# Batches of 1024 tokens for the experts, in tiles of 128 rows at one tile per step, and the stages behind them at other steps

## The diff under test

The first mixture takes its tokens by 1024, the two parts of a batch row together, in tiles of 128 rows. That is 23 tiles a batch and 92 in all. Gate and up get a PSUM bank each, in place of sharing one of two banks that alternate; the wait for the gate and that for the up part are separate. The 23 tiles of a batch are made in 23 consecutive steps, one a step, from step 43 behind the start of the scan of the batch's second part. The token buffer holds both parts, the slots and tiles are worked out once a batch, and weights are loaded once a tile. The attention starts 93 steps behind the start of the scan of its part in place of 65, the second mixture 115 in place of 87; for the last part both come five steps sooner. All in all 257 steps are made in place of 229. The last mixture is untouched.

```diff
-    TR = 80
-    NTL = (2 * H + E * (TR - 1)) // TR
-    NP = NTL // 2
-    TG, OG = 5, 4
-    MAXT = -(-H // TR)
-    W1R, W2R, BCR, UR = 4, 8, 6, 4
-    assert NTL % 20 == 0 and NTL % W2R in (0, 4) and NTL % W1R == 0
+    TR = P
+    NTL = (2 * T + E * (TR - 1)) // TR
+    GRP = 4
+    NG = -(-NTL // GRP)
+    MAXT = -(-T // TR)
+    W1R, W2R, AR, BCR, UR = 4, 2 * GRP, GRP + 1, 6, 4
+    assert PARTS == 2 and W1R == GRP
 
     SCAN0 = 15
-    D_F, D_E, D_C, D_G = 18, 29, 65, 87
-    PAIR0 = 10
-    PAIR_AT = [PAIR0 + p * 8 // 5 for p in range(NP)]
-    LOAD_AT = [PAIR_AT[p - 2] + 1 - (N if p < 2 else 0) for p in range(NP)]
+    D_F, D_E, D_C, D_G = 18, 29, 93, 115
+    TILE0 = 14
+    TILE_AT = [TILE0 + p for p in range(NTL)]
+    LOAD_AT = [TILE_AT[p - W1R] + 1 - (2 * N if p < W1R else 0) for p in range(NTL)]
+    TOKENS_AT = [TILE_AT[GRP * g] for g in range(NG)]
+    OUTS_AT = [TILE_AT[min(GRP * g + GRP, NTL) - 1] + 2 for g in range(NG)]
+    GATHER_AT = [OUTS_AT[NG - 1] + 4, OUTS_AT[NG - 1] + 10]
+    SOONER = 5
...
-        xn_f = sb("xn_f", [P, NT, D])
-        x1nT = sb("x1nT", [P, H])
+        xn_f = sb("xn_f", [P, PARTS, NT, D])
...
-        act_s = sb("act_s", [IC, 8, NJ * TR])
+        act_s = sb("act_s", [IC, AR, NJ * TR])
         sg = sb("sg", [IC, 2, NJ * TR])
-        xg = sb("xg", [TR, 2, TG, D])
-        xgT = sb("xgT", [P, 2, TG * TR])
-        yo = sb("yo", [TR, 2, OG, D])
+        xg = sb("xg", [TR, 2, GRP, D])
+        xgT = sb("xgT", [P, 2, GRP * TR])
+        yo = sb("yo", [TR, 2, GRP, D])
...
         def parts_at(t, begin):
-            return [(b, t - scan_at(b) - begin) for b in range(NB)]
+            sooner = SOONER if begin >= D_C else 0
+            return [(b, t - scan_at(b) - begin + (sooner if b == NB - 1 else 0)) for b in range(NB)]
+        def batches_at(t, begin):
+            return [(i, t - scan_at(PARTS * i + PARTS - 1) - begin) for i in range(BATCH)]
...
-            for b, k in parts_at(t, D_E):
-                for g in range(NTL // TG):
-                    if k == PAIR_AT[TG * g // 2] - 2:
-                        first.append((f"xg{g}", b))
-                for g in range(NTL // OG):
-                    if k == PAIR_AT[2 * g + 1] + 2:
-                        first.append((f"o{g}", b))
+            for i, k in batches_at(t, D_E):
+                first += [(f"xg{g}", i) for g in range(NG) if k == TOKENS_AT[g] - 2]
+                first += [(f"o{g}", i) for g in range(NG) if k == OUTS_AT[g]]
...
+            def load_weights(i, p_):
+                j = i * NTL + p_
+                if p_ == 0:
+                    sp.wait_ge(emap_ready, i + 1)
                 if j >= W1R:
                     sp.wait_ge(gu_done, j - W1R + 1)
                 if j >= W2R:
-                    g = j // OG - W2R // OG
-                    n = side_no[f"o{g % (NTL // OG)}", g // (NTL // OG)]
-                    sp.wait_ge(side_filled[n % 2], n // 2 + 1)
-                e = sp.value_load(emap[0:1, b % 2, i:i + 1], min_val=0, max_val=E - 1)
+                    wait_outputs_of(sp, j - W2R)
...
+                if 0 <= k < PARTS * NT:
+                    part, tt = k // NT, k % NT
                     if k == 0:
-                        pool.wait_ge(slot_ready, b + 1)
-                        pool.wait_ge(xn_ready["ffn"], b + 1)
-                        if b < 2:
-                            pool.wait_ge(xs_zeroed, 32)
+                        pool.wait_ge(slot_ready, i + 1)
+                        pool.wait_ge(xn_ready["ffn"], PARTS * i + PARTS)
+                        if i < 2:
+                            pool.wait_ge(xs_zeroed, 4 * 16)
                         else:
-                            for g in (NTL // TG - 2, NTL // TG - 1):
-                                pool.wait_ge(xg_loaded[g % 2], loaded_groups(b - 2, g))
+                            wait_last_two(pool, xg_loaded, i - 2)
                     for c in range(2):
                         G.indirect_dma_start(
-                            out=xs_dram[b % 2],
-                            out_offset=bass.IndirectOffsetOnAxis(ap=slot[:, b % 4, c, k:k + 1], axis=0),
-                            in_=xn_f[:, k, :], in_offset=None, bounds_check=NTL * TR - 1, oob_is_err=False)\
-                            .then_inc(xs_scattered[b % 2], 16)
-                k -= PAIR_AT[NP - 1] + 6
-                if 0 <= k < NT:
-                    if k == 0:
-                        for g in (NTL // OG - 2, NTL // OG - 1):
-                            j = b * (NTL // OG) + g
-                            pool.wait_ge(yo_stored[j % 2], j // 2 * 16 + 16)
+                            out=xs_dram[i % 2],
+                            out_offset=bass.IndirectOffsetOnAxis(ap=slot[:, i % 2, part, c, tt:tt + 1], axis=0),
+                            in_=xn_f[:, part, tt, :], in_offset=None, bounds_check=NTL * TR - 1, oob_is_err=False)\
+                            .then_inc(xs_scattered[i % 2], 16)
...
-        def gate_of(j):
-            return ps[0:IC, 4 + j % 2, 0:NJ * TR]
-
-        def up_of(j):
-            return ps[0:IC, 4 + j % 2, NJ * TR:2 * NJ * TR]
+        gate, up = ps[0:IC, 4, 0:NJ * TR], ps[0:IC, 5, 0:NJ * TR]
...
+            def experts_silu(i, k):
+                if k in TILE_AT:
+                    j = i * NTL + TILE_AT.index(k)
+                    act.wait_ge(gate_done, j + 1)
+                    if j >= 2:
+                        act.wait_ge(act_ready, j - 1)
+                    tables(SILU_TANH)
+                    S.activation(sg[:, j % 2, :], gate, ACT.Silu).then_inc(silu_ready, 1)
...
-            def gate_up(b, k):
-                if k not in PAIR_AT:
+            def gate_up(i, k):
+                if k not in TILE_AT:
                     return
-                for i in (2 * PAIR_AT.index(k), 2 * PAIR_AT.index(k) + 1):
-                    j = b * NTL + i
-                    pe.wait_ge(w_loaded[j % W2R], (j // W2R + 1) * 32)
-                    if i % TG == 0 or i == 2 * PAIR_AT.index(k):
-                        after_read(pe, f"xg{i // TG}", b)
-                    if i == 0:
-                        pe.wait_ge(sel_ready, b + 1)
-                        pe.wait_ge(bias_split, 10)
-                    if j >= 2:
-                        pe.wait_ge(act_ready, j - 1)
-                    which = sel[:, b % 2, i:i + 1].to_broadcast([BK, TR])
-                    tokens = xgT[:, (b * (NTL // TG) + i // TG) % 2, i % TG * TR:(i % TG + 1) * TR]
-                    for part, bank in ((1, gate_of(j)), (0, up_of(j))):
-                        for jj in range(NJ):
-                            at = part * I + jj * IC
-                            o_ = bank[:, jj * TR:(jj + 1) * TR]
-                            mm(o_, w1_s[:, j % W1R, at:at + IC], tokens, start=True, stop=False)
-                            last = mm(o_, bias_s[:, at:at + IC], which, start=False, stop=True)
-                    last.then_inc(gu_done, 1)
+                p_ = TILE_AT.index(k)
+                g = p_ // GRP
+                j = i * NTL + p_
+                pe.wait_ge(w_loaded[j % W2R], (j // W2R + 1) * 32)
+                if p_ % GRP == 0:
+                    after_read(pe, f"xg{g}", i)
+                if p_ == 0:
+                    pe.wait_ge(sel_ready, i + 1)
+                    pe.wait_ge(bias_split, 10)
+                which = sel[:, i % 2, p_:p_ + 1].to_broadcast([BK, TR])
+                tokens = xgT[:, (i * NG + g) % 2, p_ % GRP * TR:(p_ % GRP + 1) * TR]
+                for part, bank, free, made in ((1, gate, silu_ready, gate_done), (0, up, act_ready, gu_done)):
+                    if j:
+                        pe.wait_ge(free, j)
+                    for jj in range(NJ):
+                        at = part * I + jj * IC
+                        o_ = bank[:, jj * TR:(jj + 1) * TR]
+                        mm(o_, w1_s[:, j % W1R, at:at + IC], tokens, start=True, stop=False)
+                        last = mm(o_, bias_s[:, at:at + IC], which, start=False, stop=True)
+                    last.then_inc(made, 1)
...
+                    for m, p_ in enumerate(group(int(name[1:]))):
+                        j = b * NTL + p_
                         pe.wait_ge(act_ready, j + 1)
-                        o_ = bank[0:TR, m * D:(m + 1) * D]
+                        o_ = bank[:, m * D:(m + 1) * D]
                         for jj in range(NJ):
-                            mm(o_, act_s[:, j % 8, jj * TR:(jj + 1) * TR], w2_s[:, j % W2R, jj, :], start=(jj == 0),
+                            mm(o_, act_s[:, j % AR, jj * TR:(jj + 1) * TR], w2_s[:, j % W2R, jj, :], start=(jj == 0),
                                stop=False)
-                        last = mm(o_, sel[:, b % 2, i:i + 1].to_broadcast([BK, TR]), bias_s[:, I2:I2 + D], start=False,
+                        last = mm(o_, sel[:, b % 2, p_:p_ + 1].to_broadcast([BK, TR]), bias_s[:, I2:I2 + D], start=False,
...
+                    ranks_of_pairs(b, part)
```

(166 more changed lines are left out.)

92 lines of the change are left out of this document (37 added, 55 removed).

## What the kernel has to compute

```python
x = x + _L0_attn_ref(_layernorm(x), ...)   # selective scan, 256 channels, 16 states
x = x + _L0_ffn_ref(_layernorm(x), ...)    # the stage that is changed
x = x + _L1_attn_ref(_layernorm(x), ...)
x = x + _L1_ffn_ref(_layernorm(x), ...)

def _L0_ffn_ref(hidden_states, router_w, W1, b1, W2, b2):
    route = x @ router_w                       # x: 4096 x 128, 8 experts
    w, sel = jax.lax.top_k(route, 2)
    w = jax.nn.softmax(w, axis=-1)
    cw = jnp.zeros((T, E)).at[jnp.arange(T)[:, None], sel].add(w)
    for e in range(E):
        h = x @ W1[e] + b1[e]                  # 128 -> 2 * 336
        a, g = jnp.split(h, 2, axis=-1)
        out = out + cw[:, e:e + 1] * ((a * jax.nn.silu(g)) @ W2[e] + b2[e])
```

## Where the time went without the edit

| | |
|---|---|
| time, median of 3 | 1296.07 us (1294.04 to 1296.35) |
| the profiled execution | 1291.4 us, its span 1289.6 us |
| TensorE busy | 1002.2 us (78%), 5792 matmul instructions |
| VectorE busy | 908.5 us (70%) |
| ScalarE busy | 645.2 us (50%), of which 173 table loads 222.0 us |
| GpSimd busy | 759.4 us (59%) |
| mean granted clock of TensorE | 0.838 of full speed |

### Its profile

How to read it: one execution, slowest core, us unless ns; L and a number is a source line. 1 busy time by engine, 2 the same in 40 slices (tenths; PEclk the granted TensorE clock), 3 DMA queues, 4 the chain that set the end, 5 groups by cost and what they waited for, 6 DMA issues and landing times. The chain is left out here.

```text
span 1289.6 us, 19515 instructions
## 1 busy us (share of the span) xinstructions
PE 1002.2 (78%) x5792; PEld 705.4 (55%) x5792; DVE 908.5 (70%) x1987; ACT 645.2 (50%) x1061; POOL 759.4 (59%) x615
## 2 busy tenths in 40 slices
PE   5386874897997789779987899689869699884355
PEld 2132321565765567556765656467648588872245
DVE  2588989968866875789678969789974354456611
ACT  1465372475666456645763467447433445343322
POOL 2799778858667866776467556856761151324224
PEclk8687785997999899879977899779887789895568
DMA  7435333766677485746554675656633966741011
GB/s 216 131 87 146 98 94 92 195 176 181 176 218 200 124 214 138 198 138 179 150 144 132 156 211 161 166 142 182 185 94 91 280 172 187 183 132 27 17 48 41
DMA packets 171433, 190.38 MB, mean 148 GB/s; under 512 B 18837, under 2 KB 113486, under 8 KB 171200
## 3 DMA queue, kind: packets, MB, share of 16 engines
q1 hardware_dynamic: 164368, 174.98, 50.5%
q0 software_dynamic: 6960, 14.14, 3.6%
HBM read 169.97 MB, written 22.40 MB: 149 GB/s over the span
## 5 line engine op out<-in xcount | busy, mean ns | idle before, releaser
L545 POOL TENSOR_TENSOR ring<-chan,ring 128x512 f32<-128x512 f32 x256 | 362.3, 1430 | 199.8 <-DVE ring L1137 172.4
L890 PE MATMUL ps<-ring,consts_s 128*128 128x512 f32 x512 | 305.6, 720 | 104.1 <-POOL ring L557 74.4
L911 PE MATMUL ps<-xgT,w_s 128*112 128x80 f32 x1920 | 294.6, 295 | 38.2 <-DVE act_s L1254 21.9
L911 PEld LDWEIGHTS ps<-xgT,w_s 128*112 128x112 f32 x1920 | 288.0, 195 | 64.2 <-issue 43.0
L661 ACT ACT_TABLE_LOAD x173 | 222.0, 1283 | 154.7 <-PE ps L912 71.2
L685 ACT ACTIVATE ps<-chan,neg_a 128x512 f32<-128x512 f32 x256 | 174.6, 688 | 193.9 <-DVE ring L1137 191.0
L890 PEld LDWEIGHTS ps<-ring,consts_s 128*128 128x128 f32 x512 | 103.0, 223 | 223.9 <-issue 171.7
L1137 DVE TENSOR_TENSOR_SCAN ring<-ps,carry,ring 128x512 f32<-128x512 f32 x128 | 161.0, 1274 | 66.3 <-ACT ps L685 34.9
L912 PE MATMUL ps<-sel,bias_s 72*112 72x80 bf16 x960 | 202.1, 211 | 0.0
L1137 DVE TENSOR_TENSOR_SCAN ring<-ps,ring 128x512 f32<-128x512 f32 x128 | 153.3, 1214 | 65.9 <-ACT ps L685 40.7
L557 POOL TENSOR_TENSOR ring<-ring 128x512 f32<-128x512 f32 x128 | 167.4, 1308 | 27.9 <-PE ps L890 27.7
(11 more groups left out here) (240 smaller groups left out, 1229.5 us busy)
## 6 DMA issues: line engine op xcount, KB each, us to landing
ring<-bc_scratch SPq DMA_DIRECT2D x128, 512.0 KB, 6.2
w_s<-in_w SPq DMA_DIRECT2D x160, 336.0 KB, 4.6
w_s<-in_w SPq DMA_DIRECT2D x160, 168.0 KB, 5.5
xg<-token_scratch SPq DMA_DIRECT2D x32, 200.0 KB, 6.3
expert_scratch<-yo SPq DMA_DIRECT2D x40, 160.0 KB, 5.7
dispatch_scratch<-ring POOLq DMA_DIRECT2D x1, 2064.0 KB
chan<-dispatch_scratch SPq DMA_DIRECT2D x8, 258.0 KB, 2.8
res<-in_x SPq DMA_DIRECT2D x8, 256.0 KB, 12.9
```

The source lines that it names most:

```text
L545: G.tensor_tensor(bx[:, g % UR, :], dtu[:, b % 2, h, :], bc[:, m % BCR, 0, :], ALU.mult)\
L890: mm(yacc[:, h, :], ident, hc[:, g % UR, :], start=False, stop=(n == N - 1)).then_inc(acc_done, 1)
L911: mm(o_, w1_s[:, j % W1R, at:at + IC], tokens, start=True, stop=False)
```

## Expected

It took TensorE as nearest to full, its expert bursts stretching the step together with VectorE's other stages. 1296 - 110 (scans sooner) + 65 (60 longer tail, 5 table loads) = 1251, given as 1248 us, range 1195 to 1305.

## Measured

The edit saved 4.7% of the run time.

The changed kernel takes 1233.78 us (median of four, 1228.53 to 1234.49), 0.9534 of the kernel before, whose median of four is here 1295.05 us, with a 95% interval of 0.948 to 0.9588. Its profiled execution took 1228.53 us, the span 1226.5 us. The forecast was 1248 us, so the gain came out at some 61 us in place of 48.

What follows compares the result with a forecast made beforehand.

Steps and rivals of the forecast that it cites:

- The price of a tile: Experts on TensorE: slice at most 0.29 us at 128 rows, tile about 2.5 us for 2.3; about 160 us less.
- The scans' end: Scan stretch: TensorE's expert work and nearly two parts of later stages leave; it ends 80 to 160 us sooner, say 110.
- Behind the scans: After the last scan: 23 more steps and nearly two parts of attention there cost about 60 us.
- The last 3 us of the forecast: End of the sum: the terms gave 1251 us, the forecast said 1248 us.
- The table loads: Silu in 23 of 32 steps adds some 40 loads, 51 us on a half-idle engine; counted as 5 us.
- The rival: VectorE's chain and exponentials hold the steady step near 7.7 us; gain 35, tail costs 70, 1330 us; slower 0.17.

Runs made afterwards that it cites:

- the middle kernel: The kernel before with attention, second mixture and experts' tiles all moved later, old 80-row tiles in pairs kept; 1334.32 us, ratio 1.0271.

## Review

### Why the prediction was right, and in which steps it was not

**The main cause.** The change makes the experts' TensorE work cheaper and at the same time moves work behind the scans. Moved without the larger tiles (attention, second mixture and the experts' tiles all as late as in the change), the kernel took 1334 us, 1.0271 of the kernel before or 35 us more. With batches of 1024 tokens in tiles of 128 rows on top it takes 1234 us, 0.9534 of it. The difference of the two ratios is 95 us. Some 7 us of the 95 and of the 35 are a later first scan, which only the middle kernel has (55.3 us, 48.9 before and 48.7 in the change). The new form is thus worth 88 to 95 us, and its placement costs 28 to 35. TensorE's busy time falls from 1020 to 877 us between those two. With every float32 matmul of gate and up made twice in the changed kernel, which puts 92 us of busy time back and leaves the other engines' work as it is, the time rose to 1285 us, by ratio 49 us more. So TensorE's time for the experts is the largest part of the gain: 49 us are shown. At that rate, 0.53 us for each of busy time, the 143 us of busy time saved would be about 76 us, an estimate.

**The price of a tile: nearly right.** The prediction allowed 0.29 us for a slice of 112 outputs at 128 rows, after 0.26 at 80, from a row on 128x128 instructions, and 2.5 us for a tile with its output. Measured: 0.32 us and 2.70 us. A slice at 60% more rows costs 20% more; its two float32 weight loads take 0.28 us in either kernel. The bound of 0.29 us, worked out from 9.7 us for 80 instructions and called "at most", was too low. The saving at full clock was 373 - 248 = 125 us in place of 140.

**The scans' end: right in size, only partly in its reason.** Forecast 110 us sooner, measured 958.5 to 847.9, or 110.6. The prediction put this down to TensorE's relief together with two parts of attention and routing that leave. In the runs 43 of it come with the later stages moved alone, another 27 with the experts' tiles put later, and 40 with the new form. As the scans of the middle kernel began 7 us late, the last two are better read as 34 and 33. The new form's part holds at least the 24 that went away when TensorE's time was put back. The two reasons of the prediction are there, but the work that merely moved weighs more than the work that was saved. Luck had a part in the number. The forecast took 780 us as VectorE's busy time up to the end of the scans, took 60 to 70 off and divided by a busy share of 0.82 to 0.89. But 780 us is the sum up to 1000 us; up to 958.5 it is 758. From there the same working gives a scan stretch 107 to 185 us shorter. Measured, VectorE fell by 55 us to 703 and was busy 0.83 of the stretch, at the low end of that share.

**Behind the scans: the step that was wrong, by luck without effect.** The prediction gave back 60 us there for 23 more steps and two parts of attention, and booked no gain from cheaper tiles in that stretch; measured was 47.5 us. There are large terms of opposite sign in it. Moving the stages alone cost 48 us, putting the experts' tiles later another 67, and the new form took 67 off again. 32 us came back when TensorE's time was put back. This stretch, where TensorE is busy in over 90% of the first 212 us with the old tiles in the same place, is where cheap tiles pay most: 67 us, against 33 to 40 in the longer scan stretch. Its three lines, from the kernel with the old tiles and all stages late, behind the end of its scans:

```profile
888.00:1000.00 112.00, 101.91 (x832) 92.40 (x830) 58.89 (x224) 51.49 (x91) 37.52 (x36) 0.86 0.70 199
1000.00:1100.00 100.00, 91.72 (x759) 87.60 (x758) 42.92 (x158) 42.17 (x79) 17.11 (x16) 0.83 0.64 175
1100.00:1200.00 100.00, 80.49 (x571) 72.26 (x569) 39.35 (x162) 40.80 (x72) 26.90 (x26) 0.75 0.43 118
```

TensorE (the first figure behind the length) is busy 102 of 112, 92 of 100 and 80 of 100 us, VectorE (the third) 59, 43 and 39. That the two errors of the prediction, no gain and no price for later experts, nearly cancel is why its sum held, and that is luck: it weighed neither. The last 3 us of the forecast, from a sum of 1251 us to 1248, had no reason.

**The table loads: wrong in number, small in effect.** Forecast were some 40 more, 51 us on ScalarE; there are 181 in place of 173, and 143 in place of 140 up to the last scan. The prediction's own count of steps does not give 40. Silu in 23 of 32 steps and not in 10 of 16 is 92 steps in place of 80, and 12 more steps with two exchanges each are 24 loads. A table is exchanged back for the scan only where an exponential of the scan follows. 50 of the 92 silus end before the last scan, against 56 pairs before, so in the scan stretch the larger tiles bring no more of them. Whence the 3 more loads there come was not followed.

**The rival: fell.** It had the steady step held near 7.7 us by VectorE and the exponentials, and 1330 us in all. The step fell to 7.14 us. VectorE's wait for the exponentials before its scans, over the kernel before and the changed one:

```profile
  ACT ps L685: 75.6, 52
```

```profile
  ACT ps L696: 41.5, 33
```

But what the rival named, VectorE's chain, came near to being the limit: with four of six float32 matmuls of each tile left out, the kernel gained only 17 us more, 1216 us, and the scans ended 6 us sooner, with VectorE's busy time in the scan stretch as it was and TensorE's wait for VectorE's product up from 33.5 to 55.6 us. That it is VectorE that now sets the step is argued from this.

**Less traffic** (155 MB in place of 190) gave some 5 us by the medians, which the intervals do not tell from nothing: with the first weights of each tile moved twice the kernel took 1239 us.

**What stays open.** Some 39 to 46 us of the new form's 88 to 95 did not go away when the matmuls were doubled. TensorE's busy time was then still 51 us below that of the kernel with old tiles in the same place (969 to 1020), most of it behind the scans (294 to 335), where the granted clock was 0.82 to 0.76; so part of these is likely TensorE's as well. The separate waits for gate and up, one tile a step in place of pairs, and fewer small instructions were not tried apart. Nor were more buffers for the results of the tiles: VectorE waits 34.1 us for an output group in the changed kernel, a wait that the form brought with it. The shares of the two stretches also depend on the order in which the pieces are added.

### What to carry to other kernels

Larger tiles pay by the number of weight loads and instructions that they save, so price the slice, not the row: here 60% more rows cost 20% more per slice. Where such a change also delays stages, book both ends of the pipeline: time that leaves the steady stretch is paid behind it, and the form without the cheaper work, but with the new placement, is the right thing to measure against. Here, once the relieved engine had fallen below another in busy share, more relief brought little (64 us of busy time for 17 us).

### What the runs showed of the hardware

A product of VectorE with two SBUF inputs stretches when GpSimd works beside it. From the timeline of the changed kernel:

```profile
503.88 1.30 POOL L571 TENSOR_TENSOR ring<-ring 128x512 f32<-128x512 f32 x1
...
504.28 3.88 DVE L1162 TENSOR_TENSOR ring<-ring 128x512 f32<-128x512 f32 x1
...
505.10 2.50 POOL L559 TENSOR_TENSOR ring<-chan,ring 128x512 f32<-128x512 f32 x2
```

The same product took 0.67 us elsewhere in the kernel before. Here it took 3.88 us and ended at 508.16 us, just behind the third GpSimd product (507.60). Two of the three GpSimd products started after VectorE's and went first all the same. The mean over each kernel, in the one before, with only the later stages moved, with the old tiles later as well, and in the changed one:

```profile
L1148 DVE TENSOR_TENSOR ring<-ring 128x512 f32<-128x512 f32 x128 | 127.2, 993 | 2.1 <-PE ps L890 2.1
```

```profile
L1150 DVE TENSOR_TENSOR ring<-ring 128x512 f32<-128x512 f32 x128 | 135.3, 1057 | 0.0
```

```profile
L1150 DVE TENSOR_TENSOR ring<-ring 128x512 f32<-128x512 f32 x128 | 148.9, 1163 | 2.7 <-PE ps L892 2.7
```

```profile
L1162 DVE TENSOR_TENSOR ring<-ring 128x512 f32<-128x512 f32 x128 | 145.9, 1140 | 1.1 <-PE ps L904 1.1
```

It rose by 19 us over the kernel, a price that the prediction left out. The rise comes with the work moved out of the scan stretch, and the new form adds nothing to it. The Trainium skill, "SBUF — State Buffer", Terms, says that the two engines arbitrate for a shared pair of ports, which one of them holds for a full instruction while the other is blocked. This timeline agrees in that VectorE's product did not end while a GpSimd product ran.

The granted clock rose with TensorE's load where only the matmuls of a tile differed: 0.783 of full speed on the mean with four of six left out, 0.819 with the change, 0.851 with all doubled, between the levels of 1.2 and 2.4 GHz. TensorE was busy 67%, 72% and 76% of the span. The Trainium skill, "TensorE: Matmul & The Clock Gate", "What's actually happening", has the gate follow how busy the engine has been; these three runs agree. The mean busy share does not settle the clock by itself: with the old tiles and all stages late TensorE was busy 76% as well, at 0.823, and in the kernel before 78%, at 0.838. In the three runs a saving on TensorE gave part of itself back through the lower clock: the 128x512 matmuls of the scan, which all three have unchanged, took 710 ns on the mean with the matmuls doubled, 730 with the change and 756 with four of six left out.
